# Two attention layers and two expert layers in one kernel: the second attention's instructions in another order

**Trace summary.** One profiled execution on the slowest core, in us unless ns is written; L12 is line 12 of the kernel. 1 busy time (PEld: TensorE's weight loads), 2 busy tenths in 40 slices (PEclk: granted clock), 3 DMA queues, 4 the chain that ended last, 5 costly groups with the idle time before them and its releaser, 6 DMA issues. The chain is left out here.

```text
span 1740.5 us, 56390 instructions
## 1 busy us (share of the span) xinstructions
PE 1376.3 (79%) x19788; PEld 1060.4 (61%) x19791; DVE 1184.1 (68%) x3530; ACT 971.2 (56%) x2450; POOL 1091.5 (63%) x1338
## 2 busy tenths in 40 slices
PE   5999999649577777777278888888844899999784
PEld 3777777414477676766156666666632678877563
DVE  5888888699577777777268888888868222222165
ACT  3788888436355555554167767667735444444332
POOL 3777787400577777774776677677210777777773
PEclk9999999869899999999589989899965899999988
DMA  4211111000244444443242222222000221221174
GB/s 161 95 39 45 45 37 40 19 5 1 53 110 105 108 104 108 110 103 98 59 163 60 60 63 62 55 63 63 27 13 1 54 54 54 54 55 54 54 232 135
DMA packets 136994, 122.84 MB, mean 71 GB/s; under 512 B 27675, under 2 KB 121915, under 8 KB 136123
## 3 DMA queue, kind: packets, MB, share of 16 engines
q0 software_dynamic: 26624, 56.35, 12.8%
q1 hardware_dynamic: 110078, 64.47, 12.4%
q10 hardware_dynamic: 192, 0.67, 0.1%
HBM read 80.24 MB, written 41.18 MB: 70 GB/s over the span
## 5 line engine op out<-in xcount | busy, mean ns | idle before, releaser
L1577 POOL DMA_INDIRECT arena<-expert_rows,token_of_slot x432 | 415.8, 963 | 282.7 <-issue 221.8
L426 POOL DMA_INDIRECT arena<-slot_results,slot x256 | 250.3, 978 | 101.4 <-issue 71.1
L1968 DVE TENSOR_TENSOR arena<-bank,arena 128x352 f32<-128x352 f32 x144 | 75.4, 524 | 223.7 <-ACT arena L1947 223.7
L1901 PE MATMUL bank<-W,arena 128*128 x576 | 200.4, 472 | 0.9 <-ACT arena L1959 0.9
L1812 POOL DMA_INDIRECT token_results<-arena,slot x144 | 141.1, 980 | 54.2 <-issue 45.4
L452 POOL TENSOR_TENSOR arena<-arena,fixed 128x1024 f32<-128x1024 f32 x64 | 122.6, 1917 | 53.9 <-ACT arena L754 51.6
L1675 PE MATMUL bank<-arena 128*128 128x128 f32 x1152 | 144.0, 279 | 0.0
L1915 PEld LDWEIGHTS bank<-W,arena 128*128 128x128 f32 (+1 forms) x864 | 115.9, 193 | 38.5 <-issue 31.3
L746 ACT ACTIVATE arena<-bank 128x512 f32<-128x512 f32 x256 | 131.3, 598 | 11.4 <-PE bank L982 11.4
L1675 PEld LDWEIGHTS bank<-arena 128*128 128x128 f32 x1152 | 137.1, 195 | 0.2
L1620 PE MATMUL bank<-fixed,arena 128*128 128x128 f32 x288 | 48.0, 290 | 102.2 <-DMA arena<-expert_rows,token_of_slot 102.1
(11 more groups left out here) (231 smaller groups left out, 3442.5 us busy)
## 6 DMA issues: line engine op xcount, KB each, us to landing
slot_results<-arena SPq DMA_DIRECT2D x72, 256.0 KB, 2.4
arena<-in_ctx SPq DMA_DIRECT2D x64, 128.0 KB, 2.2
expert_rows<-arena SPq DMA_DIRECT2D x64, 128.0 KB
arena<-token_results SPq DMA_DIRECT2D x32, 256.0 KB, 3.5
arena<-expert_rows,token_of_slot POOLq DMA_INDIRECT x432, 2.5
W<-in_w SPq DMA_DIRECT2D x4, 1032.0 KB
X<-in_x SPq DMA_DIRECT2D x32, 128.0 KB, 2.2
arena<-slot_results,slot POOLq DMA_INDIRECT x256
```

The source lines that it names most:

```text
L426: nc.gpsimd.indirect_dma_start(out=gb[i.par][:, to:to + D], out_offset=None, in_=ys, in_offset=bass.IndirectOffsetOnAxis(ap=slot[:, at, k: ...
L1577: nc.gpsimd.indirect_dma_start(out=XE[n % R][:, c * ROW:(c + 1) * ROW], out_offset=None, in_=ts, in_offset=bass.IndirectOffsetOnAxis(ap=to ...
L1901: last = nc.tensor.matmul(H_[2 * r + u][:, 0:F1], XT[i.par][:, c * P:(c + 1) * P], W1a[:, bass.ds(x_e, 1), u * F1:(u + 1) * F1], start=Tru ...
```

**Old kernel.**

| | us |
|---|---|
| median of 3 runs | 1741.23 (1739.35 to 1749.11) |
| profiled execution: its time | 1742.33 |
| its span | 1740.5 |
| PE busy | 1376.3 (79%) |
| DVE busy | 1184.1 (68%) |
| ACT busy | 971.2 (56%) |
| POOL busy | 1091.5 (63%) |

**Computes.**

```python
x = x + L0_xattn(layernorm(x), ctx, ctx, mask, ...)
x = x + L0_ffn(layernorm(x), ...)
x = x + L1_xattn(layernorm(x), ctx, ctx, ...)     # the stage that is changed
x = x + L1_ffn(layernorm(x), ...)

# L1_xattn: 16 heads of 8 features
Q = Q * cos + rotate_half(Q) * sin
K = K * cos + rotate_half(K) * sin
attn = softmax(Q @ K.T / sqrt(8)); out = (attn @ V) @ Wo + bo
```

**Change tried.** Four changes of order, all in the second attention. VectorE weighs and makes the rotary sum of i + 1 before it divides i - 1. VectorE reads the logits of i - 3 inside combine, between the second partial sum and the addition to X. GpSimd issues the two gathers of k = 1 before scale_both instead of after it. ScalarE spreads the keys of i + 1 before it copies the turned rows of i - 3.

```diff
@@ body_with_gathers (GpSimd)
                         if on(4):
                             gather(i.at(4), 0)
+                        if on(4):
+                            gather(i.at(4), 1)
                         if (on(-2) or on(2)) and i.n > -2:
                             scale_both(i.at(-1), slice(0 if on(-2) else 2, 4 if on(2) else 2))
-                        if on(4):
-                            gather(i.at(4), 1)
@@ combine, body_with_sums (VectorE)
-                    def combine(i):
+                    def combine(i, logits_of):
...
                         nc.vector.tensor_tensor(two[:, :, 0:D], two[:, :, 0:D], two[:, :, D:2 * D], ALU.add
                                                 ).then_inc(s["row_sum"], 1)
+                        if logits_of is not None:
+                            read_logits(logits_of)
                         hold(dve, s["row_sum"], i.n * 2 + 2)
...
-                        if on(-1):
-                            divide(pv)
                         if on(1):
                             dve.wait_ge(s["qk_psum"], nx.g + 1)
...
                             weigh(nx, QKe, P_, bq, bk, cos, "qk")
                             rotate(nx)
+                        if on(-1):
+                            divide(pv)
                         if on(3):
-                            combine(i.at(3))
-                        if on(-3):
+                            combine(i.at(3), p3 if on(-3) else None)
+                        elif on(-3):
                             read_logits(p3)
@@ body_with_spreads (ScalarE)
                         if on(0):
                             maxima_copied(i)
+                        if on(1):
+                            spread(nx, Kbd, Kt, "kbd")
                         if on(-3):
                             rows_copied(old)
-                        if on(1):
-                            spread(nx, Kbd, Kt, "kbd")
```

**Forecast.** It took a ring of four engines, waiting on the chain through exponentials and scores, as the bound. VectorE's 11.7 us plus 0.4 for the clock gave 12.1 against 12.84, 22 us off over 30 turns: 1719 us, range 1703 to 1738.

**Outcome.** The kernel now needs 1.2% less time.

The changed kernel takes 1723.55 us (median of 4 runs, 1719.57 to 1729.73), the kernel before 1743.47 us in the same runs: a ratio of 0.9882, 95% interval 0.986 to 0.9904. The forecast was 1719, faster, range 1703 to 1738. The profiled executions stand at 1742.33 and 1719.57, 22.8 us apart; the sum had said 22. Measured from the first row sum (L579, 850.34 before and 852.33 after) to the first cast of the next stage (1289.30 and 1266.37), the second attention went from 439.0 to 414.0 us; the stages ahead of it, which are the same code, took 2 us longer in this execution.

What follows compares the result with a forecast made beforehand.

Steps and rivals of the forecast that it cites:

- the sum had said 22: Second attention: 30 turns falling from 12.84 to 12.1 us give 22 us off the profiled execution.
- Sum ahead of the division, keys ahead of the turned rows: VectorE and ScalarE: rotary sum ready 1.74 us earlier, exponentials 1.4 us earlier, scores a full microsecond earlier.
- the chain through the exponentials and the scores: Kernel before: maxima, division, weighing, sum, spread, exponentials, scores as a quick turn's last wait, 12.10 us a turn.
- Logits inside the row sum: VectorE: net zero for its work; logits 0.54 us earlier for TensorE, L677's wait of 0.52 us shrinking by 0.42.
- The new turn, set by VectorE: Second attention: quick turn of 12.10 - 0.42 = 11.68 us, bounds 11.4 to 12.1.
- Scaling behind the second gather: GpSimd and ScalarE: scaling later, maxima copies perhaps 0.2 us late; cost taken as zero, bounds 0 to 0.5 us a turn.
- One of the signs named for being wrong: ScalarE idle ahead of the input normalisation by more than 0.5 us a turn, with late maxima copies behind it.
- The port: VectorE and GpSimd excluding one another at a shared port would push GpSimd's turn past 11.7 us; left out.
- The clock: TensorE half-rate stretches: 0.57 us a turn before; 0.2 stretches a turn at 2.0 us each after.
- rival B: TensorE's clock stays at its upper level with no stretches left: 34 us off, 1707; chance 0.2.
- Rival D: Slower: weighing directly behind TensorE's longest piece, half-rate stretches hit most turns; at 0.85 a turn, 1758; chance 0.1.

Runs made afterwards that it cites:

- e9: Kernel before with rotary sum ahead of division, keys ahead of turned rows, and five unused matmuls a turn behind the gate product: 1726.2 us, ratio 0.9933.
- e7: Kernel before plus six unused 128x128 matmuls a turn, three behind the gate product and three ahead of the scores: 1722.5 us, ratio 0.9904.
- e10: Kernel before with only the logits read inside the row sum: 1741.0 us, ratio 1.0012 to the kernel before.
- e5: Changed kernel with the logits read behind the row sum again: 1748.8 us, ratio 1.0059 to the kernel before.
- e4: Changed kernel with the second gather pair behind the scaling again: 1720.9 us, ratio 0.9894 to the kernel before.
- e3: Kernel before with the rotary sum ahead of the division and keys ahead of the turned rows, nothing else: 1747.3 us, ratio 1.0041.
- e1: Kernel before with only the rotary sum moved ahead of the division: 1754.1 us, ratio 1.0073.
- e12: Changed kernel with the last layer's weight loads issued in the middle of the second attention: 1721.1 us, ratio 0.9893 to the kernel before.
- e8: Changed kernel with VectorE's loop in the second attention unrolled to four iterations a pass instead of two: 1716.8 us, ratio 0.9874 to the kernel before.
- e13: Changed kernel with VectorE's loop by four, two unused matmuls a turn and weights loaded in the middle: 1714.5 us, ratio 0.9854 to the kernel before.

**Why the prediction was right, point by point.**

In short: the forecast of 22 us met 20 in the medians and 25 in the stage. That VectorE would set the new turn, with its waits gone, was right. That the numbers agree so well is in part luck: several sizes in the sum were off, and they offset one another.

**Sum ahead of the division, keys ahead of the turned rows.** The steps went as worked out: no wait ahead of the weighing in a quick turn, spread at the sum's end, scores a microsecond earlier in the turn. The reading of the kernel before, that the chain through the exponentials and the scores was the last wait of a quick turn, was only half the truth. In the earlier trace rows itself the maxima at 1063.16 have no wait ahead of them, while L677 has 0.52 us. And e9 against e7 shows 12.24 against 12.26 us a turn. ScalarE and VectorE bounded the quick turn together, within a tenth or two (e10, with VectorE's wait gone and ScalarE's chain as before, has turns of 11.93 and 12.10 at its quickest), and freeing ScalarE alone frees nothing.

**Logits inside the row sum.** The mechanism was right: L677's wait goes, and VectorE's own work stays as it was. The size was not. The forecast took 0.42 us off the wait; all 0.52 went, and from the statistics' start to that of L677 it is now 0.41 us (1135.42 to 1135.83) instead of 1.00, 0.59 less. Nor was its weight seen. The forecast has it as "Net zero for VectorE" in one paragraph; without it the changed kernel is about 30 us slower (e5). The edits were never costed apart, and so the forecast missed that the sum moved ahead makes the logits later (TensorE waits 1.29 us instead of 0.82) and that the logits' move has to pay this back.

**The new turn, set by VectorE.** 11.68 forecast, 11.63 measured, and here luck comes in. The forecast took its 0.42 off a turn of 12.10. That is the shorter of two that alternate, 12.10 and 12.41; their mean is 12.26 (e7), and it fell by 0.63. Too small a saving from too short a turn gave the right number.

**Scaling behind the second gather.** One of the signs named for being wrong did show: ScalarE waits 60.9 us over the stage ahead of L840, 2.2 each time, and the maxima copies behind it come late. "Perhaps 0.2 us late" was 0.57 at L984 in the turn shown, 16.2 us over the stage. It is hidden in quick turns, as e4 has the same 11.43 and 11.82. It isn't hidden when GpSimd itself stops.

**The port.** The forecast set the port rule aside on one row of 0.94 us. That row was not typical. In the changed kernel between 930 and 1215 us, the issue of a gather with no add beside it on VectorE that reads two operands of the arena (the kernel's working buffer) took 0.95 us on average and 1.02 at most (113 of them); beside the rotary sum 22 of 34 took longer than 1.0, up to 1.34; beside L579 and L581 together all 21 did, 1.14 on average. So gathers mostly take longer beside such adds, by 0.1 to 0.4 us, which fits the rule; that a shared port is the reason is not shown. What stands is that this doesn't hold the stage: GpSimd's gathers end in time in turns of 11.43 too. From the changed kernel (VectorE, GpSimd):

```profile
1142.57 0.69 DVE L674 TENSOR_TENSOR arena<-arena 128x512 f32<-128x512 f32 x1
1142.81 1.27 POOL L426 DMA_INDIRECT arena<-slot_results,slot  x1 [0.31 <-issue]
```

**The clock.** This was the term that was most mis-sized. For the kernel before, the total was right: I had put the quick turn at 12.27 and the clock's share at 0.57 us a turn; with the clock held up it is 12.26 (e7), a share of 0.58. It is spread over 14 turns of 30, about 1.2 us each, and not over some 10 at 1.64. For the changed kernel I took 0.2 stretches a turn at 2.0 us each, 0.4 us. Measured are 0.98 of full clock from 885 to 1240, and of the 30 turns the long third one and three others at a lower mean clock: two of 12.67 and 12.62 us, 1.0 over the quick ones each, and the last. That is rival B, which had a chance of 0.2. Two more turns, of 12.90 and 12.91, are at full clock and follow GpSimd's stops.

At 11.63 a turn the gain would have been 36 us: 30 x (12.84 - 11.63). It came to 25 in the stage. The third turn gave back 5.7 (17.36 against 11.63), the four turns of 12.6 to 12.9 together 4.6, and some 1 us went at the ends. The sum had put the third turn's stop and GpSimd's at nothing, and had charged 12 us (30 x 0.4) for the clock, where the two slow turns inside the stage cost 2: errors of opposite sign, and the total was near by luck.

The Trainium skill's rule (TensorE: Matmul & The Clock Gate, What's actually happening), that the clock follows how busy the engine has lately been, agrees with e7 and e9, where added work raised it from 0.92 and 0.89 to 1.00. The busy time of the whole stage doesn't tell it, though: TensorE is busy for 300.0 of 355 us in e3 at a clock of 0.89 (work at the lower level counts for longer there), and for about 308 us both in e4 at 0.94 and in the changed kernel at 0.98.

**Rival D** is what e1, e3 and e5 show. With the weighing directly behind TensorE's long piece and the wait ahead of the output product grown to 1.2 to 1.7 us, a stretch at the lower level comes in 21 to 26 of 30 turns. In e1 that is 0.87 stretches a turn and 1754 us, where the forecast had written 0.85 and 1758. The forecast called it unlikely with "TensorE gets less idle"; the runs show that this depends on the logits, not on the sum and the keys.

What stays open: why 0.8 us of idle time at one place and 1.0 at another bring a slow stretch in about half the turns, while 0.75 and 1.3 us close together bring it in most; what stops TensorE in its third turn and GpSimd for 2.1 us; and whether e12's turn is worth anything in time.

**What to carry to other kernels.**

In a ring of engines cost each edit of order without the others before adding them up: here two of the three that matter make the kernel slower alone, and the third does nothing alone. Before crediting an order with a gain, fill TensorE's waits in the kernel before with matmuls that nobody reads: that separates what the order costs from what the clock costs, in one run. Here it left 6 of the 25 us in the stage to the order itself. Look at a stage's first turns apart from its steady ones; a one-time stop of 5 us takes away more than half of what 0.3 us a turn gains over 30 turns. And where turns alternate, take a saving off their mean, not off the one that was read.

**What the runs showed of the hardware that was not expected.**

Waits of 0.7 and 1.2 us a turn, with one product of 0.58 us between them, came with a granted clock of 0.89 of full, though the engine was busy for 300 of 355 us (e3); five 128x128 matmuls in the second of them brought it to 1.00 and the ratio from 1.0041 to 0.9933. A loop's return cost VectorE 0.3 to 0.4 us, seen once every second turn as idle time that ended by "issue", and every fourth in e8. The issue of a gather took 0.94 to 1.02 us alone and up to 1.34 beside an add of VectorE with two arena operands. TensorE stopped once for 3.7 us without a semaphore while weight loads ran at 350 GB/s, and for 1.7 us in e13, where they were issued later; the kernel before, with the same loads, and e12, with later ones, had no such stop.
